# Sum over d of layer 0's direct rows moved to four additions on GpSimd, and a 15th tile of layer 1 split

### What is the reference?

```python
x0 = e                                              # (1024, 39, 16) gathered embeddings
z0 = einsum('bid,bjd->bdij', x0, x0)                # all field pairs
cur0 = relu(einsum('bdk,kl->bld', z0, W0))          # layer 0, 128 rows
next_h, direct0 = split(cur0, 2, axis=1)            # 64 hidden rows, 64 direct rows
z1 = einsum('bid,bjd->bdij', x0, next_h)
cur1 = relu(einsum('bdk,kl->bld', z1, W1))          # layer 1, 128 rows
z = sum(concatenate([direct0, cur1], axis=1), axis=-1)   # the sum over d (16)
h = relu(concatenate([z, dense_ctx], axis=1) @ W_top1 + b_top1)
y = relu(h @ W_top2 + b_top2) @ W_top3
```

### What does the change do?

The reduction over d of layer 0's direct rows leaves VectorE. GpSimd does it instead by four additions that halve 16 to 8, 4, 2 and 1, in units 0 and 1 after the first and second difference of unit 0, for unit 2 in unit 1, and for unit u + 2 after the third difference of unit u. Each addition waits for the one before. VectorE takes three slices instead of two in step t = 2, so that 15 tiles of 20 are split and 5 are plain, and VectorE forms 10 differences instead of 9.

```diff
-DVE_LO = (2, 2, 2, 3)
+DVE_LO = (2, 2, 3, 3)
 POOL_LO = (2, 2, 1, 0)
...
+            def sum0(u):
+                pool.wait_ge(act0_done, u + 1)
+                if u:
+                    pool.wait_ge(sum0_done, u)
+                rows = act0[u % 2][0:HALF, :].rearrange("p (s d) -> p s d", d=DIM)
+                nc.gpsimd.tensor_tensor(eights[:], rows[:, :, 0:DIM // 2], rows[:, :, DIM // 2:], ALU.add).then_inc(folded, 1)
+                pool.wait_ge(folded, 3 * u + 1)
+                nc.gpsimd.tensor_tensor(fours[:], eights[:, :, 0:DIM // 4], eights[:, :, DIM // 4:], ALU.add).then_inc(folded, 1)
+                pool.wait_ge(folded, 3 * u + 2)
+                nc.gpsimd.tensor_tensor(twos[:], fours[:, :, 0:DIM // 8], fours[:, :, DIM // 8:], ALU.add).then_inc(folded, 1)
+                pool.wait_ge(folded, 3 * u + 3)
+                nc.gpsimd.tensor_tensor(top0[0:HALF, u * S:(u + 1) * S], twos[:, :, 0], twos[:, :, 1], ALU.add).then_inc(sum0_done, 1)
...
                     if t in POOLED:
                         make_plo(u, t)
+                    if u == 0 and t < 2:
+                        sum0(t)
+                    elif u == 1 and t == 0:
+                        sum0(2)
+                    elif 0 < u < UNITS - 2 and t == 2:
+                        sum0(u + 2)
                     for _ in range(POOL_GATHERS[t]):
...
-            def sum0(u):
-                dve.wait_ge(act0_done, u + 1)
-                nc.vector.tensor_reduce(top0[0:HALF, u * S:(u + 1) * S], act0[u % 2][0:HALF, :].rearrange("p (s d) -> p s d", d=DIM), AX.X, ALU.add).then_inc(sum0_done, 1)
...
-            sum0(0)
-            sum0(1)
...
                 make_products(u, 3)
-                if 0 < u < UNITS - 2:
-                    sum0(u + 2)
                 make_lo(u, 3)
-                if u == 0:
-                    sum0(2)
             sum1(UNITS - 1)
```

More of the change, by code:

```diff
@@ L103, in tower @@
         act1 = [sb(f"act1_{k}", [P, U]) for k in range(2)]
+        eights = sb("eights", [HALF, S, DIM // 2])
+        fours = sb("fours", [HALF, S, DIM // 4])
+        twos = sb("twos", [HALF, S, DIM // 8])
         low = sb("low", [P, BATCH])
@@ L151, in tower @@
         h_stored = [sem(f"h_stored{k}") for k in range(2)]
+        folded = sem("folded")
         sum0_done = sem("sum0_done")
```

### What did one profiled run look like?

How to read it: one execution, slowest core, us unless ns; L and a number is a source line. 1 busy time by engine, 2 the same in 40 slices (tenths; PEclk the granted TensorE clock), 3 DMA queues, 4 the chain that set the end, 5 groups by cost and what they waited for, 6 DMA issues and landing times.

```text
span 786.0 us, 7726 instructions
## 1 busy us (share of the span) xinstructions
PE 728.5 (93%) x2480; PEld 448.3 (57%) x2480; DVE 692.1 (88%) x515; ACT 379.3 (48%) x538; POOL 499.7 (64%) x420
## 2 busy tenths in 40 slices
PE   0747699899999999999999999999999999999996
PEld 0314365456666666656666666656666666666654
DVE  1228598999999999999999999999999999999893
ACT  1004345455455555455445555455445555455452
POOL 6765388678667766777667766677667776423230
PEclk9968799999999999999999999999999999999999
DMA  4577789888878777888778877987777877875500
GB/s 122 133 173 195 157 201 209 183 200 194 203 177 194 185 187 177 210 206 190 173 166 192 195 185 172 211 210 187 175 169 193 190 186 174 205 200 128 121 0 0
DMA packets 101836, 136.18 MB, mean 173 GB/s; under 512 B 73148, under 2 KB 79727, under 8 KB 89861
## 3 DMA queue, kind: packets, MB, share of 16 engines
q1 hardware_dynamic: 91252, 131.75, 69.1%
q0 software_dynamic: 10240, 2.64, 3.5%
q10 hardware_dynamic: 304, 1.31, 0.6%
HBM read 127.46 MB, written 8.20 MB: 173 GB/s over the span
## 4 chain that ended last, share of the span: by engine, by line
PE 80%; DMA 8%; DVE 3%; POOL 3%; issue 2%; SPq 2%; ACT 1%; DVEq 0%; POOLq 0%
PE cur L530 18%; PE cur L510 13%; PE cur L537 12%; PE cur L538 12%; PE cur L513 10%; PE cur L544 7%; DMA near<-x_dram 5%; PE cur L520 4%; POOL emb L176 3%; PE mlp_ps L558 2%; PE mlp_ps L566 2%; DMA x_dram<-emb 2%; DVE zr L453 1%; SPq L216 1%; DMA h_dram<-act 1%
## 5 line engine op out<-in xcount | busy, mean ns | idle before, releaser
L176 POOL DMA_INDIRECT emb<-table,ids_sb x320 | 305.8, 956 | 88.2 <-issue 76.5
L185 POOL TENSOR_TENSOR z_plo<-zr,z_hi 128x1024 fp32r<-128x1024 f32 (+1 forms) x96 | 193.7, 2018 | 181.1 <-ACT z_hi L319 151.1
L314 ACT ACTIVATE z_hi<-zs 128x1024 fp32r<-128x1024 f32 (+1 forms) x128 | 145.2, 1135 | 286.5 <-DVE zs L448 286.5
L537 PE MATMUL cur<-z_hi,w_hi 128*128 128x512 f32 x448 | 230.0, 513 | 0.0
L453 DVE TENSOR_TENSOR zr<-feat_rep,factor 128x1536 f32<-128x1536 f32 (+1 forms) x128 | 206.2, 1611 | 0.0
L530 PE MATMUL cur<-zr,w_sb 128*128 128x512 f32 x384 | 187.8, 598 | 7.6 <-DVE zr L453 7.5
L461 DVE TENSOR_TENSOR z_lo<-zs,z_hi 128x1024 fp32r<-128x1024 f32 (+1 forms) x128 | 172.4, 1347 | 9.8 <-PE cur L544 8.6
L448 DVE TENSOR_TENSOR zs<-feat_rep,factor 128x1024 f32<-128x1024 f32 (+1 forms) x128 | 173.4, 1354 | 8.3 <-ACT factor L339 4.7
L538 PE MATMUL cur<-z_hi,w_lo 128*128 128x512 f32 x448 | 178.1, 398 | 0.0
L510 PE MATMUL cur<-z,w_sb 117*128 117x512 f32 x256 | 121.8, 620 | 19.2 <-DVE z L434 19.2
L537 PEld LDWEIGHTS cur<-z_hi,w_hi 128*128 128x128 f32 x448 | 85.0, 190 | 45.9 <-issue 26.2
(11 more groups left out here) (30 smaller groups left out, 321.7 us busy)
## 6 DMA issues: line engine op xcount, KB each, us to landing
feat_rep<-x_dram SPq DMA_DIRECT2D x32, 1280.0 KB, 8.7
hid_rep<-h_dram SPq DMA_DIRECT2D x31, 1024.0 KB, 13.0
near<-x_dram SPq DMA_DIRECT2D x32, 936.0 KB
own<-x_dram SPq DMA_DIRECT2D x32, 234.0 KB
hop<-x_dram SPq DMA_DIRECT2D x32, 234.0 KB
emb<-table,ids_sb POOLq DMA_INDIRECT x320
h_dram<-act SPq DMA_DIRECT2D x30, 128.0 KB, 4.0
x_dram<-emb SPq DMA_DIRECT2D x32, 80.0 KB
```

What stands on the lines that cost most here:

```text
L176: nc.gpsimd.indirect_dma_start(emb[q][:, g, :], None, table, bass.IndirectOffsetOnAxis(ids_sb[:, k:k + 1], 0)).then_inc(gathered[q], 16)
L185: nc.gpsimd.tensor_tensor(z_plo[k % PLO_BUFS][:, 0:POOL_LO[t], :], zr[n % ZR_BUFS][:, 0:POOL_LO[t], :], z_hi[n % HI_BUFS][:, DVE_LO[t]:SPL ...
L314: nc.scalar.activation(z_hi[n % HI_BUFS][:, 0:DVE_LO[t], :], zs[:, 0:DVE_LO[t], :], ACT.Copy).then_inc(hi_made, 1)
L537: nc.tensor.matmul(cur1[:], w1_hi[:, S_AT[t] + s, :], z_hi[n % HI_BUFS][:, s, :], start=False, stop=False)
```

### How fast was the old version?

| what | us |
|---|---|
| median of 3 runs (lowest, highest) | 786.66 (785.48, 787.22) |
| the profiled execution, time and span | 787.82, 786.0 |
| TensorE busy | 728.5 (93%) |
| VectorE busy | 692.1 (88%) |
| ScalarE busy | 379.3 (48%) |
| GpSimd busy | 499.7 (64%) |
| zs of 2 slices, of 3 slices (VectorE, mean) | 1.218, 1.763 |
| zr of 3 slices, of 2 slices (VectorE, mean) | 1.744, 1.214 |
| z_lo of 2 slices, of 3 slices (VectorE, mean) | 1.215, 1.741 |

### What happened to the run time?

Run time went up by 1.4%.

| what | before | after |
|---|---|---|
| median, us (lowest, highest) | 786.07 (785.41, 787.22), 4 runs | 797.16 (796.26, 799.54), 4 runs |
| span of the profiled execution, us | 786.0 | 797.7 |

The ratio is 1.0142, with a 95% interval of 1.0119 to 1.0166: the kernel became 1.4% slower, 11 us. The forecast of 787.7 us and its range up to 791.5 us missed. The kernel before has one run more here than in the table ahead of the prediction, so its median is 786.07 us and not 786.66.

What follows compares the result with a forecast made beforehand. TensorE was taken to set the pace in the steady stretch, with VectorE just behind. The terms: 786.7 - 5 (TensorE) + 1 (last two units) + 4 (stall on near) + 1 (next unit) = 787.7 us, range 783.0 to 791.5.

Steps and rivals of the forecast that it cites:

- TensorE sets the pace and VectorE is only just behind it.: Steady stretch: TensorE is busy in all 40 slices but the first ten or so, with VectorE only just behind.
- A split tile costs TensorE 0.70 us in place of 0.86 us, 0.16 us a unit, 5 us in all.: TensorE: three passes of 0.235 us replace two plain passes totalling 0.86 us, saving 0.16 us per unit, 5 us over 32.
- VectorE gives up 0.67 us, takes 0.55 + 0.55 - 0.53 us, ends a shade lighter, and lets TensorE's saving through.: VectorE, each unit: loses a 0.67 us reduction; third slice adds 0.55 us each to zs and z_lo, takes 0.53 off zr.
- GpSimd needs 2.3 us a unit for the sums, and late gathers make the stall on near some 4 us longer, with 1 us more behind it.: First units: two sums delay unit 5's gather, lengthening VectorE's 3.78 us stall on near by some 4 us; next unit 1.
- VectorE pays about 1 us in the last two units.: Last two units: VectorE leads and has no reduction to shed, so the third slice costs about 1 us.

### Why was the prediction wrong?

In each step VectorE forms the product zs of the slices that it will split, then the product zr of the others, and then the difference z_lo of zs and z_hi, which ScalarE has meanwhile rounded from zs. The main cause: a z_lo of three slices that follows right on a zr of two makes VectorE wait 0.40 us for ScalarE's z_hi, and the kernel after has this shape twice a unit (63 waits, 25.1 us; before 3 waits, 1.2 us). VectorE's own unit was 21.49 us before, below TensorE's 22.06 us, and is 22.40 us after, above the 21.92 us that TensorE needs by itself. So VectorE sets the pace. The 25 units from the first product of unit 6 to that of the last unit took 8.7 us more, of the 11.7 us between the spans; 2.4 us were lost ahead of them and 0.6 us behind. The forecast had this stretch gaining most of 5 us.

**"TensorE sets the pace and VectorE is only just behind it."** Right for the kernel before: when two of VectorE's three far tiles of layer 0 were left out, 1.07 us a unit, that kernel still took 88.24 us for four units, to the hundredth what it took with all its work.

**"A split tile costs TensorE 0.70 us in place of 0.86 us, 0.16 us a unit, 5 us in all."** Right as a mechanism and nearly in size in the steady stretch: with VectorE relieved in this way, 15 split tiles ran at 21.92 us a unit and 14 at 22.06, 0.14 us apart. In the whole time of these two kernels no gain is shown: 786.25 us (782.62 to 787.25) with 15 and 784.56 us (780.88 to 787.80) with 14. None of the saving reached the end of the kernel after, where VectorE sets the pace.

**"VectorE gives up 0.67 us, takes 0.55 + 0.55 - 0.53 us, ends a shade lighter, and lets TensorE's saving through."** This is the step that failed. One term of it was misread: by the table's means (1.741 - 1.215 us) the third slice costs z_lo 0.53 us and not 0.55, so the slice comes to 0.54 us. That is small, and the busy time came out near: four units hold 85.95 us before and 86.00 us after. What the step left out is idle time. The reduction stood between zr and z_lo at t = 3, where VectorE would otherwise have waited 0.40 us, so taking it away saved 0.09 us and not 0.67: with the split alone, and the reduction left on VectorE, a unit took 22.49 us, against 22.40 without it. The third slice at t = 2 cost not 0.54 us but about 1.0: t = 2 took 4.11 us from its zs to the next (416.60 to 420.71) and takes 5.13 (399.66 to 404.79). The last steps of the kernel before showed it, as the reduction isn't done in the last two units:

```profile
750.19 1.76 DVE L448 TENSOR_TENSOR zs<-feat_rep,factor 128x1536 f32<-128x1536 f32 x1
751.86 1.21 DVE L453 TENSOR_TENSOR zr<-feat_rep,factor 128x1024 f32<-128x1024 f32 x1
753.47 1.76 DVE L461 TENSOR_TENSOR z_lo<-zs,z_hi 128x1536 fp32r<-128x1536 f32 x1 [0.40 <-ACT z_hi L314]
```

The split alone, without any change on GpSimd, took 798.86 us, 1.0152 of the kernel before (1.0116 to 1.0188), as slow as the whole change. Reordering alone shows that the waits are the cause. With layer 1's sum moved between the products and the difference of t = 2, and every engine's work unchanged, the kernel took 791.14 us. That is 1.0044 of the kernel before (1.0020 to 1.0067) where the change has 1.0142, with 33 waits in place of 63 and a unit of 22.11 us.

**"GpSimd needs 2.3 us a unit for the sums, and late gathers make the stall on near some 4 us longer, with 1 us more behind it."** The additions take 2.09 us from the first to the next gather. They do push the gathers: from GpSimd's first difference of unit 1 to the gather that the store of unit 5 waits for, 15.67 us passed before and 18.51 us after. It is 18.48 to 18.53 us in every kernel profiled with the four additions, and 14.74 to 15.67 us in those with one or none. But little of this reached the store for certain. The store started 2.3 to 3.3 us behind this gather with the four additions and 3.0 to 6.1 us behind it with one or none, so that from the same difference to the store it took 20.8 to 21.8 us in the ones and 18.7 to 21.6 us in the others. The store of unit 5 went from 116.90 to 119.49 us, and VectorE's product behind it, which needs near, from 138.80 to 140.96 us, about half the size forecast. Over all profiles this product starts at 138.78 to 140.96 us with the four additions and at 137.05 to 139.72 us with one or none, so the ranges overlap. The stall itself went only from 3.78 to 4.01 us, since VectorE came later too. With the sums moved alone the kernel took 788.95 us, a ratio of 1.0024 (1.0007 to 1.0041), some 2 us in all. How much of it is the gathers and how much the scatter between executions stays open.

**"VectorE pays about 1 us in the last two units."** From the first product of layer 0 of the last unit to the end: 73.8 us before, 74.4 us after, 0.6 us.

The Trainium skill, Perfetto Trace Analysis, section Identifying the Most-Contended Engine, calls the engine with the highest occupancy the most contended, but takes the busy share of the weight loads (and the share of peak) for TensorE, since matmul busy time measures its closeness to its limit badly. The traces agree that matmul busy time misleads: TensorE shows 91% and VectorE 87% in the kernel after, and VectorE sets the pace. The weight loads do not settle it either: at 57% before and after, against VectorE's 88% and 87%, they would name VectorE in both kernels, and TensorE paced the one before. Here the chain that ended last and the length of the unit told the two apart.

The Trainium skill, SBUF — State Buffer, section SBUF: two separate sides, says that VectorE and GpSimd share a port pair that one of them holds alone, though only for some kinds of VectorE's instructions, those in a two-port mode or with two inputs in SBUF. VectorE's products and differences here have one of their two inputs in PSUM. No cost of this kind appears: GpSimd's difference of two slices took 2.384 us before and 2.385 after, VectorE's zs of three slices 1.763 and 1.756 us.

### What carries over to other kernels?

Before an instruction is taken from a busy engine, look at what follows it: if that waits for another engine, the instruction was filling a gap, and its removal gains only what exceeds the gap. Cost a change of slice sizes as a round trip (product, the other engine's rounding, difference) against what stands between, not as a sum of busy times. A place where the filler is missing already, such as the last units, shows the naked wait. What the waits cost then depends on the pace of the others: with two far tiles left out, 58 such waits cost the steady stretch nothing, since VectorE's unit stayed below TensorE's.

### What did the runs show of the hardware?

When one engine's in-order work sets the pace, the period is constant to about 0.01 us in the steady stretch (22.40, 22.49 and 22.11 us in three kernels), where TensorE's pace shows the pattern of its extra matmuls (21.80, 21.71, 21.96, 22.77). With the sums moved alone GpSimd was 78% busy, with 6.4 us more work in four units (68.67 us against 62.23), and the four units still took 88.24 us. A VectorE instruction that waits for the VectorE instruction right ahead of it started 0.18 us later than one that does not (1.32 us against 1.14 us behind the start of the same difference of two slices). In one profiled execution TensorE's clock fell to about its lower level (0.52 of full speed granted) for the end of the tower's first layer and its second, which cost about 2 us. TensorE had begun on the tower after 1.61 us of idle time; it did the same in the profile of the kernel after, where these layers ran at 1.00.
